# Four causal attention heads scheduled as one run of query groups, with gate, mixing and norm on GpSimd

## The diff under test

The hardware loop over heads is gone. The units of all heads stand in one list, ordered by head, then group, then expert, so that the four experts of a group follow each other; a head and a group make a step (`st`), 32 in all. The projections of a step (X, five Q, V) are put into the list two steps ahead, one after each E, and use the same three rotating banks as M, T, O, G and H. Queries are kept in three buffers by step, keys and values in two by head. The tail is done per step (Z): VectorE subtracts the gate's maximum, ScalarE applies Exp, and GpSimd does the mixing and the norm with folded sums in place of reductions and with powers -1 and -0.5 in place of reciprocal and square root. VectorE's tail over 4096 rows is gone.

```diff
+STEPS = HEADS * G
+QBUFS, XBUFS = 3, 4
+RING = (4, 5, 6)
...
 class Schedule:
     def __init__(self):
-        units = [(e, sg) for e in range(QS) for sg in range(G)]
+        self.units = [(n, sg, e) for n in range(HEADS) for sg in range(G) for e in range(QS)]
...
+        def projection(st):
+            return [("X", st)] + [("Q", st, e) for e in range(QS + 1)] + [("V", st)]
...
-            while m < min(upto, len(blocks)):
+            while m < min(upto, len(blocks)) and blocks[m][1] // QS < projected:
...
+        for st in range(2):
+            ev.extend(projection(st))
+        projected = 2
+        coming = []
         maxima(FIRST_LEAD)
-        for u, (e, sg) in enumerate(units):
+        for u, (n, sg, e) in enumerate(self.units):
+            if e == 0 and u // QS + 2 < STEPS:
+                coming = projection(u // QS + 2)
             for p in range(2 * sg + 2):
...
                 maxima(goal - 1)
+                if coming:
+                    ev.append(coming.pop(0))
+                    if not coming:
+                        projected += 1
                 if len(waiting) > DELAY + 1:
...
-        self.users = [x for x in ev if x[0] in "MTOGH"]
+        self.users = [x for x in ev if x[0] in "MTOGHXQV"]
...
+            st = self.owed // QS
+            self.late += [("G", st), ("H", st), ("Z", st)]
...
     # TensorE
+                if x[0] == "X":
+                    st = x[1]
+                    bank = ring_wait(x)
+                    nc.tensor.matmul(bank[0:STACK, :], h.hlw3[:, head(st), :, :].rearrange("p k o -> p (k o)"),
+                                     core.xT[:, cols(st)], start=True, stop=True).then_inc(s["sx_sums"], 1)
+                elif x[0] == "Q":
+                    _, st, e = x
+                    bank = ring_wait(x)
+                    pe.wait_ge(s["sx_split"], st + 1)
...
     # ScalarE
+                elif x[0] == "Z":
+                    st = x[1]
+                    act.wait_ge(s["shifted"], st + 1)
+                    g = h.gs[:, st % 2, :, :]
+                    nc.scalar.activation(g, g, ACT.Exp).then_inc(s["gs_exp"], 1)
...
     # GpSimd, one in-order program: the split of the maxima, and
+            def fold(t, width):
+                while width > 1:
+                    width //= 2
+                    nc.gpsimd.tensor_tensor(t[:, :, 0:width], t[:, :, 0:width], t[:, :, width:2 * width], ALU.add)
+                    pool.drain()
...
+                elif x[0] == "Z":
...
+                    pool.wait_ge(s["gs_exp"], st + 1)
+                    nc.gpsimd.tensor_tensor(mixed.rearrange("p r e d -> p (r e) d"),
+                                            h.at[:, st % 2, :, :, :].rearrange("p r e d -> p (r e) d"),
+                                            over(g.rearrange("p r e -> p (r e)"), HD), ALU.mult)
+                    pool.drain()
+                    fold(g, QS)
+                    nc.gpsimd.tensor_tensor(scale, g[:, :, 0], h.minus[:, 0, :], ALU.pow)
...
+                    fold(sums, HD // 2)
...
+                    nc.gpsimd.tensor_tensor(sums, hn, hn, ALU.mult)
+                    pool.drain()
+                    fold(sums, HD)
...
+                    nc.gpsimd.tensor_tensor(scale, scale, h.minus[:, 1, :], ALU.pow)
...
+                    pool.drain().then_inc(s["z_done"], 1)
...
     # VectorE
+                elif x[0] == "O":
...
+                    if e == 0 and st >= 2:
+                        dve.wait_ge(s["z_done"], st - 1)
...
-                dve.drain()
-                softmax_rows(nc, dve, h.gs[:, :, :], h.stat[:, :], s["shifted"], s["gs_exp"], n + 1)
-                nc.vector.tensor_copy(h.hn[:, :, :], h.sx[:, :, :])
-                for e in range(QS):
-                    nc.vector.tensor_tensor(h.tmp[:, :, :], h.at[:, :, e * HD:(e + 1) * HD],
-                                            over(h.gs[:, :, e], HD), ALU.mult)
...
```

More of the change, by code:

```diff
@@ L1451, in __init__, with _turn_back, _close @@
         self.dve_events = list(ev)
[L1452 to L1459, removed]
+        for i in range(len(self.dve_events) - 2, -1, -1):
+            here, behind = self.dve_events[i:i + 2]
+            if here[0] in "OXQ" and behind[0] == "M":
+                self.dve_events[i:i + 2] = [behind, here]
+    def _turn_back(self, ev):
         ev.append(("O", self.owed))
-        if units[self.owed][0] == QS - 1:
-            self.gate += [("G", self.owed), ("H", self.owed)]
+        if self.units[self.owed][2] == QS - 1:
+            st = self.owed // QS
+            self.late += [("G", st), ("H", st), ("Z", st)]
         self.owed = None
-    def _close(self, ev, a, b, units):
+    def _close(self, ev, a, b):
         ev += [a, b]
         _, u, p, _k = b
-        if self.gate:
-            ev.append(self.gate.pop(0))
+        if self.late:
+            ev.append(self.late.pop(0))
         if self.owed is not None:
-            self._turn_back(ev, units)
-        if p == 2 * units[u][1] + 1:
+            self._turn_back(ev)
+        if p == 2 * self.units[u][1] + 1:
             self.owed = u
@@ L1500, in _ @@
         def _(pe):
[L1501 to L1526, removed]
@@ new lines, in ring_wait @@
+            def ring_wait(x):
+                t = sch.turn[x]
+                if t >= len(RING):
+                    old = sch.users[t - len(RING)]
+                    pe.wait_ge(released[old[0]], sch.rank[old])
+                return ring_bank(x)
+            pe.wait_ge(s["weights"], 1)
+            for x in sch.events:
+                if x[0] == "X":
[7 more added lines that the diff above has]
+                    pe.wait_ge(s["sx_split"], st + 1)
+                    w = h.wqs[:, head(st), e, :, :] if e < QS else h.wks[:, head(st), :, :]
+                    nc.tensor.matmul(bank[0:STACK, :], w.rearrange("r k o -> r (k o)"), h.sxs[:, st % 2, :],
+                                     start=True, stop=True).then_inc(s["qk_sums"], 1)
+                elif x[0] == "V":
+                    st = x[1]
+                    bank = ring_wait(x)
@@ L1527, in _ @@
                     for r in range(GT):
-                        last = nc.tensor.matmul(core.psum[7][:, r * 2 * HD:(r + 1) * 2 * HD],
-                                                h.sxT[0:HD, g % 2, r * P:(r + 1) * P], h.wvi_n[:, :],
+                        last = nc.tensor.matmul(bank[:, r * 2 * HD:(r + 1) * 2 * HD],
+                                                h.sxT[0:HD, st % 2, r * P:(r + 1) * P],
+                                                h.wvi[:, head(st), :, :].rearrange("p k o -> p (k o)"),
@@ new lines, in _ @@
+                elif x[0] == "M":
+                    _, u, r, c = x
+                    n, sg, e = sch.units[u]
+                    bank = ring_wait(x)
+                    if r == 0 and c == 0:
+                        pe.wait_ge(s["qk_split"], (QS + 1) * (u // QS + 1))
+                    width = GW if c < sg else (r + 1) * P
+                    last = nc.tensor.matmul(bank[:, 0:width], h.qT[0:STACK, u // QS % QBUFS, e, r * P:(r + 1) * P],
+                                            h.kT[0:STACK, n % 2, c * GW:c * GW + width], start=True, stop=(c < sg))
+                    if c == sg:
+                        last = nc.tensor.matmul(bank[:, r * P:(r + 1) * P], h.unit[:, :], h.tri[:, :],
+                                                start=False, stop=True)
+                    last.then_inc(s["m_full"], 1)
+                elif x[0] == "T":
+                    u = x[1]
+                    bank = ring_wait(x)
+                    pe.wait_ge(s["m3_ready"], u + 1)
+                    for r in range(GT):
+                        last = nc.tensor.matmul(bank[STACK:STACK + 3, r * P:(r + 1) * P],
+                                                h.m3[:, u % QS, r, :], core.ident16[:, :], start=True, stop=True)
+                    last.then_inc(s["mt_full"], 1)
+                elif x[0] == "E":
+                    _, u, p, k = x
+                    n, sg, e = sch.units[u]
+                    if p == 0:
+                        pe.wait_ge(s["mt_read"], u + 1)
+                    if k >= 2:
+                        pe.wait_ge(s["exped"], k - 1)
+                    for jj in range(2):
+                        j = 2 * p + jj
+                        lo = max(0, j - GT * sg) * P
+                        bank = core.psum[2 * (k % 2) + jj]
+                        diag = j >= GT * sg
+                        last = nc.tensor.matmul(bank[:, lo:GW], h.kT[:, n % 2, j * P:(j + 1) * P],
+                                                h.qT[:, u // QS % QBUFS, e, lo:GW], start=True, stop=not diag)
+                        if diag:
+                            last = nc.tensor.matmul(bank[:, lo:lo + P], h.unit[:, :], h.triT[:, :],
+                                                    start=False, stop=True)
+                    last.then_inc(s["s_full"], 1)
+                elif x[0] == "A":
+                    _, u, p, k = x
```

(117 more changed lines are left out.)

358 lines of the change are left out of this document (111 added, 247 removed).

## What the kernel has to compute

```python
sx = jnp.einsum('bsh,ndh->bnsd', x, hl_w) + hl_b[None, :, None, :]
pad = sx == 0
q = jnp.einsum('bnsd,neod->bneso', sx, wq)
k = jnp.einsum('bnsd,nod->bnso', sx, wk)
v = jnp.einsum('bnsd,nod->bnso', sx, wv)
scores = jnp.einsum('bnesd,bntd->bnest', q, k) * d ** 0.5 + causal
att = jax.nn.softmax(scores, axis=-1)
qkv = jnp.where(pad[:, :, None], 0.0, jnp.einsum('bnest,bntd->bnesd', att, v))
out = jnp.transpose(qkv, (0, 1, 3, 2, 4)).reshape(b, nh, s, ne * d)
gs = jax.nn.softmax(jnp.einsum('bnsf,nef->bnse', out, gate_w) + gate_b[None, :, None, :], axis=-1)
mixed = jnp.einsum('bnsed,bnse->bnsd', out.reshape(b, nh, s, ne, d), gs)
hn = layernorm(mixed + resid, ln_g, ln_b)      # resid is sx here
...
```

## Where the time went without the edit

| what | value |
|---|---|
| median of 3 runs | 5832.96 us (5821.7 to 5834.08) |
| profiled execution, its own time | 5812.12 us |
| span of the profile | 5810.3 us |
| TensorE matmuls busy | 4864.2 us (84% of the span) |
| VectorE busy | 3601.6 us (62%) |
| ScalarE busy | 2416.8 us (42%) |
| GpSimd busy | 610.7 us (11%) |
| mean granted TensorE clock | 0.916 of full speed |

### Its profile

One profiled execution on the slowest core, in us unless ns is written; L12 is line 12 of the kernel. 1 busy time (PEld: TensorE's weight loads), 2 busy tenths in 40 slices (PEclk: granted clock), 3 DMA queues, 4 the chain that ended last, 5 costly groups with the idle time before them and its releaser, 6 DMA issues. The chain is left out here.

```text
span 5810.3 us, 86708 instructions
## 1 busy us (share of the span) xinstructions
PE 4864.2 (84%) x28912; PEld 3004.0 (52%) x28912; DVE 3601.6 (62%) x5545; ACT 2416.8 (42%) x3267; POOL 610.7 (11%) x614
## 2 busy tenths in 40 slices
PE   6797958887999889997999979999447776796999
PEld 2496747774333333343333433334236765596676
DVE  8603569986666476665766656664578985603444
ACT  1002436664555445554455544555135444301222
POOL 0000013330000000000000000000034541001000
PEclk9898989997999979998999979999669888897999
DMA  0282023320000000000000000000033320184000
GB/s 22 100 292 89 0 88 144 131 101 4 1 1 1 1 1 1 1 1 1 1 1 1 1 1 1 1 1 1 0 116 125 120 101 12 45 303 144 1 0 14
DMA packets 36108, 286.22 MB, mean 49 GB/s; under 512 B 5989, under 2 KB 16797, under 8 KB 19197
## 3 DMA queue, kind: packets, MB, share of 16 engines
q1 hardware_dynamic: 35837, 282.82, 13.3%
HBM read 280.71 MB, written 2.10 MB: 49 GB/s over the span
## 5 line engine op out<-in xcount | busy, mean ns | idle before, releaser
L1758 DVE TENSOR_REDUCE l1f_pm<-banks 128x1 f32<-128x512 f32 (+3 forms) x2304 | 1380.9, 641 | 735.0 <-PE banks L1552 570.8
L1671 ACT ACTIVATE l1f_PT<-banks 128x1024 f32<-128x1024 f32 (+4 forms) x1408 | 1075.5, 811 | 976.6 <-PE banks L1579 783.9
L1594 PE MATMUL banks<-l1f_PT,l1f_V 128*64 128x512 f32 (+3 forms) x4608 | 1079.2, 572 | 0.0
L1552 PE MATMUL banks<-l1f_kT,l1f_qT 96*128 96x512 f16 (+3 forms) x2304 | 783.4, 373 | 79.4 <-DVE x_normed L1773 63.2
L1579 PE MATMUL banks<-l1f_qT,l1f_kT 99*128 99x512 f16 (+3 forms) x2304 | 659.2, 363 | 0.0
L1594 PEld LDWEIGHTS banks<-l1f_PT,l1f_V 128*64 128x64 f32 x4608 | 315.1, 136 | 515.1 <-issue 415.9
L1552 PEld LDWEIGHTS banks<-l1f_kT,l1f_qT 96*128 96x128 f16 x2304 | 230.7, 102 | 587.1 <-DVE l1f_pm L1758 227.4
L1142 PE MATMUL banks<-l2g_R,l2a_PT 128*128 128x129 f32 x2048 | 307.4, 298 | 112.8 <-ACT l2a_PT L1095 108.4
L980 DVE CUSTOM_DVE_ANT_0 l2a_L<-l2a_A,l2a_mask 128x4096 f32<-128x4096 f32 x32 | 381.7, 11929 | 3.7
L1142 PEld LDWEIGHTS banks<-l2g_R,l2a_PT 128*128 128x128 f32 x2048 | 276.1, 209 | 132.8 <-ACT l2a_PT L1095 129.2
L1057 POOL TENSOR_TENSOR l2a_A<-l2a_A,x_normedT 128x4096 f32<-128x4096 f32 x32 | 283.8, 8868 | 267.1 <-DVEq L991 267.1
(11 more groups left out here) (398 smaller groups left out, 6805.1 us busy)
## 6 DMA issues: line engine op xcount, KB each, us to landing
l0a_at<-adjT_dram SPq DMA_DIRECT2D x32, 2048.0 KB, 7.8
l1a_A<-adj_dram SPq DMA_DIRECT2D x32, 2048.0 KB, 7.8
l2a_A<-adj_dram SPq DMA_DIRECT2D x32, 2048.0 KB, 7.9
l3a_at<-adjT_dram SPq DMA_DIRECT2D x32, 2048.0 KB, 7.8
l3f_w<-L_ffn_w_dram SPq DMA_DIRECT2D x2, 1364.0 KB
out_dram<-x_nat SPq DMA_DIRECT2D x1, 2048.0 KB, 8.7
l2f_w<-L_ffn_expert_w_dram SPq DMA_DIRECT2D x3, 384.0 KB, 5.1
l0f_w<-L_ffn_W_dram SPq DMA_DIRECT2D x1, 1024.0 KB, 5.6
```

The lines of the kernel that those rows point to most:

```text
L1552: last = nc.tensor.matmul(bank[:, 0:width], h.qT[0:STACK, e, (sg * GT + r) * P:(sg * GT + r + 1) * P], h.kT[0:STACK, c * GW:c * GW + width ...
L1594: last = nc.tensor.matmul(core.psum[7][half:half + VW, lo:GW], h.V[:, j, :], h.PT[:, k % SLOTS, jj, lo:GW], start=(p == 0 and (sg > 0 or j ...
L1671: last = nc.scalar.activation(h.PT[:, k % SLOTS, jj, lo:GW], core.banks[:, b + jj.start:b + jj.stop, lo:GW], ACT.Exp, scale=ROOT)
L1758: nc.vector.tensor_reduce(h.pm[:, r, c:c + 1], ring_bank(x)[:, 0:width], AX.X, ALU.max).then_inc(s["m_read"], 1)
```

## On the chip

New time over old: 1.0035, so close to no change.

The changed kernel takes 5854.2 us (median of 6 runs, 5845.38 to 5859.34) against 5834.13 us for the kernel before. The ratio is 1.0035 with a 95% interval of 1.0022 to 1.0048: it is slower by 0.35%, where 140 us less were forecast. The profiled execution took 5853.8 us, close to the median; that of the kernel before took 5812.1 us, 22 us less than its median, so the two traces are 42 us apart and not 20.

The account below looks back on a forecast made before the run. TensorE was taken to bound attention inside a head, with the loss at breaks between heads. At best 210 us gained, about 70 us given back: net 140 us less, 5690 us, between 5600 and 5800, faster with chance 0.85.

Parts of the forecast that it names:

- What is given back: Projections' waits in three rotating banks, 1 to 2 us a step, plus GpSimd's tail: about 70 us in 32 steps.
- GpSimd's tail: Per-step Z on GpSimd, some 27 operations, roughly 14 us; delays the maxima's split, costing small groups a few us.
- rival: Z takes 25 us or more, T waits about 7 us in most steps, clock falls: about 5880 us; slower, chance 0.11.
- The prize: Breaks between heads: about 64 us each, four 256 us; removing the three inner ones gains at best 210 us.
- the 97% of the middle of a head: Attention inside a head, 2150 to 2680 us: TensorE busy 511.61 of 530 us at clock 1.00.
- the first maxima: First maxima of a head, after the break: about 6 us less at the full clock.
- what stays at the start and the end: Start: two groups' projections and first maxima, about 30 us; end: one tail on GpSimd, about 15 us.
- at best: Gain from removing the breaks before anything is given back: 210 us, so 5623 us.

## Review

### Why the prediction was wrong

**The cause of the outcome.** The change did remove the breaks, but put the projections so close together that TensorE waited for their banks and lost its clock. With the projections after every second pair of score blocks instead of every pair, and nothing else changed, the kernel took 5751.1 us in place of 5854.2 us, and was 79 us faster than the one before, timed beside it. The second cause is GpSimd's unbroken tail: with its arithmetic left out the kernel took 5766.7 us, and with both 5716.0 us.

**What is given back: this step failed most.** The prediction set about 70 us for two costs: 1 to 2 us of waits a step for the projections, which rotate through three banks, and a few us in small groups for GpSimd's tail. Measured, taking both away was worth 138 us (5854 - 5716, good to about 8 us), spreading the projections alone 103 us. The waits were about twice the estimate: 100 us in 32 steps before projections, 3.1 us a step. The reason was in the diff: seven users more in a rotation of three banks, one after each pair with two blocks of row maxima in it, so that each third user is a projection, which holds its bank for two engines' passes.

**The clock: put on the wrong side of the sum.** The prediction took for granted that without the break all work runs at the full clock, and let the clock fall only in its rival, through GpSimd. The clock fell all the same, in the place told of below behind waits of 0.6 to 1.3 us that came close together: TensorE was busy at 0.50 for 173 us in the attention after the change, against 70 us before it, and 77 us once the projections were spread. Over the whole layer, projections included, it was 198 us after against 159 us before. So the low clock of the breaks did not go away; as much and more of it came back inside the attention. The Trainium skill, TensorE: Matmul & The Clock Gate, "A second HAM failure mode: psum-queue depth-cycling", tells of a kernel in which short idle times between groups of matmuls, as they rotate through PSUM banks, make the clock swing between its two levels. The trace agrees: at the start of the largest group of the first head TensorE was 80% busy over 16 us, and ran the next 10 us at a mean of 0.66; with the projections spread, it was 96% busy and stayed at 1.00. How often the clock falls is not explained by the sum of the waits alone: in the largest groups TensorE waited 24.4 us both with the tail cut out and with it in pieces, and was busy at 0.50 for 4 us and for 28 us.

**The prize: too large.** The prediction set 64 us lost in each break beside 21 us for the projections' own work, by taking the 97% of the middle of a head for the whole head and by halving the projections' time as if all of it had run at 0.50. By the trace before, TensorE's part of the attention takes 616 us of the 685 us of a head (2093.7 to 2709.8 us in the second, the third begins at 2777.6 us), so the break with its projections was 67 to 70 us and not 85. The projections ran at 0.50 for only 76 of their 147 busy us in four heads. These windows hold most of the projections of the second and of the third head; the figure before the last two is the clock:

```profile
2050.00:2100.00 50.00, 45.28 (x144) 22.72 (x144) 40.94 (x83) 29.28 (x56) 0.80 (x4) 0.64 0.00 1
...
2750.00:2800.00 50.00, 43.25 (x172) 19.37 (x171) 46.53 (x90) 28.83 (x54) 2.41 (x12) 0.76 0.00 1
```

At the full clock they are thus about 27 us a head (147 less half of 76, over four), and not 21 us; with the projections spread, 30 of the 32 steps took 103 us, which is 27 us a head as well. Worked out again with these figures, and with the prediction's 6 us for the first maxima and 45 us for what stays at the start and the end, a break was worth about 47 us and all of them about 143 us, an estimate, where "at best" was 210 us. With both causes of loss taken away the kernel was 110 us below the one before, timed beside it. VectorE's tail of a head, cut to its last addition, was worth 22 us a head (89 us in all).

**GpSimd's tail: right in length by luck, wrong in weight.** It took 14.2 us, the forecast was about 14 us. But the forecast's own terms, 27 operations at 0.3 us and 2050 elements at 8868/4096 ns, add up to 12.5 us; the two powers took 1.02 us each, which no row had shown, and that filled most of the difference. Leaving its work out was worth 87 us, 38 us of it waits and about 33 us the clock (66 us less at 0.50, half of it lost). The rival's picture, a tail of 25 us and TensorE waiting for the split maxima in most steps, did not come: these waits were 44 us in all, 28 us of them in the third group of each head, mostly some 6 us at a time. The rival's end, a slower kernel because the clock falls, did come, by the other road.

**What was not the cause.** The new order of the units: in the kernel before, with the order alone changed, 5826.0 us against 5827.0 us. The engine for the tail: on VectorE, in pieces, the kernel took 5884.0 us, slower than on GpSimd (5824.4 us).

### What to carry to other kernels

When work moves into a rotation of a few buffers, count which user meets which: with three banks and a period of three users, a slow user always meets another slow one, and one line that doubles its distance was worth 103 us here. Price such a change with the clock in the sum: here short waits close together went with more TensorE time at half speed (173 us against 77 us), so waits that stood in a break by themselves can cost as much when they are spread among full work. A long piece of work in the in-order program of an engine that also serves a short, urgent step should be cut and put around it; here that was worth 30 us, where leaving the piece out was worth 87 us.

### What the runs showed that I had not expected

- A power on GpSimd over 128 x 4 elements takes 1.02 us, five times a subtraction of the same size (0.20 us).
- Relief of waits is not a gain by itself: with one pair left free between a step's first projection (X) and the next ones the waits of the attention fell by 13 us and the time stayed at 5852.5 us, while TensorE's busy time at the low clock rose by 33 us, half of which is lost. What made the clock fall more often there is not settled.
- Savings overlap through the clock: 103 us and 87 us alone were 138 us together, while two cuts that both left the projections' density alone (GpSimd's tail, and VectorE's pass over the projected queries and keys) added up almost fully, 87 and 70 us to 145 us.
